# Two hybrid layers on one core: layer-zero weights multiplied out node by node, queries from the finished node

## The edit

The setup is replaced by a fifth lane, `fold`, whose stages stand once in the same sorted order, and by three groups of loads instead of two. Only the first node's weights, the columns and the first sequence are loaded ahead. The raw weights lie in buffers that layer one and its experts use later. Queries of all nodes are formed from the node with `wmq`; the folds for `wqq` and `woq` and their biases are gone, and the `node` stage moves from the side lane into the cell lane. The two transposes of the row maxima, each 128 by 4, become one of 128 by 8, and its ScalarE copy is 8 by 128 instead of 4 by 256. `START` and `PLACES` get new numbers for every stage of every engine. The diff, cut to its core:

```diff
-    CELL += [("values", "B", _c, 0), ("values", "B", _c, 1), ("out", "B", _c), ("post_b", _c), ("ctx", _c)]
-CELL += [("node", NODES - 1), ("end_y",), ("end_root",), ("end_apply",), ("end_scale",), ("end_x",)]
+    CELL += [("values", "B", _c, 0), ("values", "B", _c, 1), ("out", "B", _c), ("post_b", _c), ("ctx", _c), ("node", _c)]
+CELL += [("end_y",), ("end_root",), ("end_apply",), ("end_scale",), ("end_x",)]
 for _c in range(NODES):
-    SIDE += [("node", _c - 1)] if _c else []
     SIDE += [("k", _c), ("v", _c)]
+FOLD = []
+for _c in range(NODES):
+    FOLD += [("fold", _c), ("bias", _c)] + ([] if _c else [("table",)])
+FOLD += [("bias_end",), ("w12",), ("bias_ff",)] + [("dt_fold", _k) for _k in range(CH)] + [("consts",)]
+LANES = {"fold": FOLD, "cell": CELL, "side": SIDE, "raw": RAW, "one": LAYER1}
...
+            sp.dma_start(x_in[:, 0, :, :], t["x"][0].rearrange("(a p) d -> p a d", p=P)).then_inc(x_loaded.of(0), 16)
             for dst, src in first:
                 sp.dma_start(dst, src).then_inc(s_first, 16)
...
             pe.wait_ge(s_first, 16 * N_FIRST)
-            pe.wait_ge(s_memset, 1)
-            for c in range(NODES):
-                (eq, _), (ek, _), (ev, _) = PLAN[c]
-                o = setup_banks[n % len(setup_banks)]
-                setup([(o[:, 0:2 * P], raw_we_t[:, eq, :], raw_wq[:, c, :, :], True, True),
-                       (o[:, 2 * P:4 * P], raw_we_t[:, ek, :], raw_wk[:, c, :, :], True, True)], len(setup_banks))
...
-            pe.wait_ge(s_load, 16 * N_LOADS)
-            for c in range(NODES - 1):
-                pe.wait_ge(s_dve0, 2 * NODES)
-                o = ps[n % 2]
-                setup([(o[:, 0:2 * P], raw_weq_t[:, c, :], wmq[:, c + 1, :, :], True, True),
-                       (o[:, 2 * P:4 * P], raw_wo_t[:, c, :], wmq[:, c + 1, :, :], True, True)])
...
+            pe.wait_ge(s_memset, SETUP_POOL)
+            def fold(b, c):
+                (eq, _), (ek, _), (ev, _) = PLAN[c]
+                if c == 1:
+                    pe.wait_ge(s_more, 16 * N_MORE)
+                o = take(b, ("fold", c, 0))
+                pe.matmul(o[:, 0:2 * P], raw_we_t(eq), raw_wq[:, c, :, :], start=True, stop=True)
+                pe.matmul(o[:, 2 * P:4 * P], raw_we_t(ek), raw_wk[:, c, :, :], start=True, stop=True).then_inc(s_ps, 1)
+                o = take(b, ("fold", c, 1))
+                pe.matmul(o[:, 0:D], raw_we_t(ev), raw_wv[:, c, :], start=True, stop=True)
+                for i, (w, e) in enumerate(((raw_wq[:, c, 0, :], eq), (raw_wq[:, c, 1, :], eq), (raw_wk[:, c, 0, :], ek), (raw_wk[:, c, 1, :], ek), (raw_wv[:, c, :], ev))):
+                    mm = pe.matmul(o[:, D + i:D + i + 1], w, col("be", e), start=True, stop=True)
+                mm.then_inc(s_ps, 1)
...
+            def folded(b, c):
+                if b == 0:
+                    pe.wait_ge(*fold_done.at(b, 2 * c + 1))
             def queries(b, c):
-                node_input(b, c - 1 if c else 0)
+                node_input(b, c)
+                folded(b, c)
                 o = take(b, ("q", c))
-                if c:
-                    for g in range(2):
-                        pe.matmul(o[:, g * L:(g + 1) * L], wqq[:, c - 1, g, :], nt[:, b % 2, c - 1, :], start=(g == 0), stop=False)
-                    pe.wait_ge(*ctx_t_done.at(b, c - 1))
-                    for g in range(2):
-                        mm = pe.matmul(o[:, g * L:(g + 1) * L], woq[:, c - 1, g, :], ctx_bt[:, b % 2, :], start=False, stop=(g == 1))
...
+                for g in range(2):
+                    mm = pe.matmul(o[:, g * L:(g + 1) * L], wmq[:, c, g, :], nt[:, b % 2, c, :], start=True, stop=True)
                 mm.then_inc(s_ps, 1)
...
-                for qc in range(2):
-                    mm = pe.transpose(o[0:4, qc * P:(qc + 1) * P], rowmax[kind][:, side, k % 2, :, qc], ident[:, :])
-                mm.then_inc(s_ps, 1)
+                pe.transpose(o[0:8, 0:P], rowmax[kind][:, side, k % 2, :, :].rearrange("p h q -> p (h q)"), ident[:, :]).then_inc(s_ps, 1)
```

More of the change, by code:

```diff
@@ L84 @@
 LAYER1 += [("expert_y", EX - 1), ("store",)]
-LANES = {"cell": CELL, "side": SIDE, "raw": RAW, "one": LAYER1}
+FOLD = []
[3 more added lines that the diff above has]
+LANES = {"fold": FOLD, "cell": CELL, "side": SIDE, "raw": RAW, "one": LAYER1}
 ON = {
     "sync": "load rows t_rows a_write a_stack pos v_read o_write o_read weights store",
-    "tensor": "prep_t q k v max rows score values post_b post_a ctx node aproj values_a gather wo_y ab_t ff_y "
+    "tensor": "fold bias bias_end w12 bias_ff dt_fold table prep_t q k v max rows score values post_b post_a ctx node aproj values_a gather wo_y ab_t ff_y "
@@ L90 @@
               "z_t inproj bcdt state x2 h_t ffn ffn_out router expert expert_y",
-    "scalar": "prep_t q k v rows exp out ctx node aproj values_a gather ab_t "
+    "scalar": "table prep_t q k v rows exp out ctx node aproj values_a gather ab_t "
               "z_t inproj xc bcdt sp_u sp_z state h_t ffn ffn_t router expert",
-    "vector": "prep_stats prep_apply top post_b post_a end_y end_apply end_x wo_y wo_apply ff_y ff_apply "
+    "vector": "fold bias bias_end w12 bias_ff dt_fold consts prep_stats prep_apply top post_b post_a end_y end_apply end_x wo_y wo_apply ff_y ff_apply "
@@ L102 @@
-    "side": [1010, 25288, 49508, 73761, 98072, 122281, 146596, 170858],
-    "raw": [66, 24346, 48604, 72942, 97189, 121477, 145724, 170050],
-    "one": [13, 24300, 48573, 72877, 97147, 121436, 145708, 169948],
+    "fold": [450819, 482544, 555372, 587420, 656341, 774179, 822457, 943559],
+    "cell": [68, 24330, 48595, 72863, 97156, 121417, 145684, 169952],
+    "side": [1612, 26181, 50452, 74684, 99030, 123269, 147553, 171821],
+    "raw": [546, 24785, 49084, 73347, 97618, 121871, 146173, 170453],
@@ L105 @@
+    "one": [0, 24262, 48541, 72825, 97082, 121354, 145602, 169496],
 }
@@ new lines @@
+        "cell": [74476, 76471, 82872, 85100, 86383, 87361, 87673, 89908, 89918, 90875, 91190, 91504, 91995, 92601, 93747, 94917, 94918, 95231, 95251,
[4 rows of a table added]
+        "side": [77881, 83737, 90853, 92399, 96277, 96572, 100269, 101952, 106403, 107714, 111900, 112071],
+        "raw": [79916, 95134, 97493, 99019, 102341, 103415, 103422, 103433, 104019, 105214, 106945, 108323, 108333, 108800, 109512, 110593, 111546,
+            111921, 113606, 114224, 115328, 115827, 116136, 118468, 119364, 119622],
+        "one": [126594, 126927, 128183, 129258, 129551, 130934, 132380, 133383, 134291, 134374, 135537, 139780, 141507, 142796, 142801, 143600,
+            143755, 144498, 145453, 145469, 145492, 145883, 146243, 147203, 147414, 147417, 147488, 147507, 147813, 147932, 148000, 148719, 148722,
+            148723, 149101, 149465, 149736, 150498, 150809, 151260, 151715],
@@ L124 @@
     },
     "scalar": {
[L126 to L135, removed]
+        "fold": [-400129],
@@ new lines @@
+        "side": [79656, 84050, 90481, 91685, 96351, 97022, 102232, 103820, 106511, 107962, 111749, 111976],
+        "raw": [82053, 95173, 101190, 104318, 104319, 105241, 105773, 106634, 106691, 108813, 109041, 109922, 109935, 111215, 113259, 113973, 114209,
+            114865, 115887, 119224],
+        "one": [128889, 129048, 129279, 129331, 129813, 130351, 130950, 131221, 131352, 131535, 131951, 133881, 134819, 135789, 141057, 141277,
+            141291, 141685, 141756, 143646, 144763, 145201, 145926, 145935, 146517, 147687, 147783, 148031, 149056, 149490, 150662, 150663, 150787,
+            151496, 152155, 152792],
@@ L140 @@
+        "cell": [70430, 70438, 82158, 82565, 84331, 84470, 86780, 88867, 89039, 92086, 92101, 94310, 95100, 95107, 96061, 96159, 102229, 102657,
+            102849, 103988, 104195, 106156, 107204, 107223, 107777, 107779, 110526, 112034, 112084, 112933, 112947, 117083, 117723, 118145, 118562],
         "side": [],
[L141 to L145, removed]
+        "raw": [94010, 94043, 104257, 104544, 104553, 107144, 107160, 107162, 109993, 110079, 110081, 112293, 115447, 116365, 117121, 117452],
@@ L146 @@
+        "one": [122198, 122907, 122918, 123330, 127211, 127494, 127723, 129020, 129039, 129416, 129929, 130324, 130687, 131381, 132055, 132688,
+            134674, 134675, 135126, 136125, 136707, 137206, 138019, 138077, 138079, 139337, 140919, 140923, 141610, 142003, 142068, 142445, 142549,
+            142566, 143007, 143505, 144317, 144391, 145210, 145804, 146585, 146597, 146695, 146925, 147889, 150109, 150158, 150596, 150918, 151057,
+            151061, 151962, 151977],
     },
     "gpsimd": {
-        "cell": [69467, 110120, 111590],
+        "fold": [-345168],
@@ L149 @@
+        "cell": [66065, 108408, 109972],
         "side": [],
-        "raw": [90179, 106128, 108033, 108232, 114170],
-        "one": [119150, 120608, 120619, 121090, 121101, 121120, 122448, 122463, 122842, 122846, 122908, 123225, 126533, 128075, 129625],
+        "raw": [77268, 101053, 107016, 107307, 108969],
```

(146 more changed lines are left out.)

221 lines of the change are left out of this document (93 added, 128 removed), and 7 rows, old and new, of the table PLACES.

## What the kernel has to compute

```python
# cells of layer zero; D = 128, 8 heads, 6 nodes
for c in range(NUM_NOD):
    nsrc = min(c + 1, MAX_PREV)
    snode = c - nsrc
    eq, ek, ev = (lind + nsrc - 1, lind, lind + nsrc // 2)
    in_q, in_k, in_v = (c - 1, snode, snode + nsrc // 2)
    q = ew[c, 0] * (nodes[in_q] @ We[eq] + be[eq])
    k = ew[c, 1] * (nodes[in_k] @ We[ek] + be[ek])
    v = ew[c, 2] * (nodes[in_v] @ We[ev] + be[ev])
    o = _mha(q, k, v, Wq[c], Wk[c], Wv[c], Wo[c])   # projects, softmax, @ Wo
    nodes[c] = act_w[c] * o + q
    lind += nsrc
out = layernorm(nodes[5]) * ln_g + ln_b

xn = layernorm(x);  x = x + L0_attention(xn) + L0_cells(xn)      # 16 heads of 8, rel_bias
xn = layernorm(x);  x = x + L1_mamba_and_ffn(xn) + L1_experts(xn)  # 16 states; 8 experts, top 2
```

## Where the time went without the edit

| | before |
|---|---|
| time, median of 3 runs | 1613.3 us (1610.91 to 1619.73) |
| time of the profiled execution, and its span | 1612.63 us, 1610.8 us |
| TensorE matmuls busy | 1276.5 us (79%), 10896 instructions |
| VectorE busy | 1072.7 us (67%), 1757 instructions |
| ScalarE busy | 748.0 us (46%), 1420 instructions |
| GpSimd busy | 274.1 us (17%), 277 instructions |
| mean granted TensorE clock | 0.909 |
| chain that ended last, by engine | TensorE 54%, VectorE 20%, ScalarE 11%, issue 10% |

### Profiler output for the unedited kernel

One profiled execution on the slowest core, in us unless ns is written; L12 is line 12 of the kernel. 1 busy time (PEld: TensorE's weight loads), 2 busy tenths in 40 slices (PEclk: granted clock), 3 DMA queues, 4 the chain that ended last, 5 costly groups with the idle time before them and its releaser, 6 DMA issues.

```text
span 1610.8 us, 28689 instructions
## 1 busy us (share of the span) xinstructions
PE 1276.5 (79%) x10896; PEld 881.3 (55%) x10896; DVE 1072.7 (67%) x1757; ACT 748.0 (46%) x1420; POOL 274.1 (17%) x277
## 2 busy tenths in 40 slices
PE   6767786768897799778996899779977898678328
PEld 5434454435684468545763568446754676347217
DVE  2313335497759866896769776986689676966775
ACT  0133353455555454646445555655464544453322
POOL 0000002032101311131103210221113110221260
PEclk9769899889998899989998999989998999799659
DMA  5132001001210112011200121011201110102102
GB/s 201 17 57 28 11 5 37 1 7 45 54 55 4 50 38 70 5 50 34 59 19 10 45 50 57 2 51 38 69 5 50 37 55 18 40 8 66 43 0 69
DMA packets 108358, 62.98 MB, mean 39 GB/s; under 512 B 71168, under 2 KB 90144, under 8 KB 108096
## 3 DMA queue, kind: packets, MB, share of 16 engines
q1 hardware_dynamic: 108224, 61.15, 14.0%
HBM read 54.02 MB, written 6.59 MB: 38 GB/s over the span
## 4 chain that ended last, share of the span: by engine, by line
PE 54%; DVE 20%; ACT 11%; issue 10%; DMA 2%; POOL 1%; SPq 0%; DVEq 0%; ACTq 0%; POOLq 0%
PE strips L802 7%; PE strips L785 7%; PE attn_out L815 6%; PE ps L975 6%; DVE hb L1448 6%; PE ps L963 5%; ACT probs L1066 5%; DVE hb L1443 3%; PE attn_out L822 3%; DVE rowmax_B L1307 3%; PE ps L728 2%; PE ps L646 2%; PE ps L731 2%; DVE work L1417 2%; DMA w_e<-in_w_e 2%
## 5 line engine op out<-in xcount | busy, mean ns | idle before, releaser
L1066 ACT ACTIVATE probs<-strips 128x1024 f32<-128x1024 f32 x256 | 249.8, 1020 | 119.4 <-PE strips L802 119.4
L1307 DVE TENSOR_REDUCE rowmax_B<-strips 128x4 f32<-128x1024 f32 x192 | 225.9, 1218 | 90.5 <-PE strips L785 89.2
L802 PE MATMUL strips<-qs_b,ks_b 32*128 32x256 f32 x1536 | 117.5, 421 | 53.4 <-ACT probs L1066 47.4
L1448 DVE TENSOR_TENSOR_SCAN hb<-da,hb 128x1024 f32<-128x1024 f32 x64 | 157.9, 2467 | 2.2
L785 PE MATMUL strips<-ks_b,qs_b 32*128 32x256 f32 x1536 | 125.0, 444 | 35.1 <-ACT probs L1066 22.3
L1534 DVE SCALAR_TENSOR_TENSOR work<-hb,ps 128x512 f32<-128x512 f32 x128 | 87.0, 684 | 93.9 <-ACT hb L1192 92.8
L1192 ACT ACTIVATE hb<-ps 128x512 f32<-128x512 f32 x128 | 76.5, 597 | 127.9 <-PE ps L975 126.0
L975 PE MATMUL ps<-ze,w_e 128*128 128x256 f32 x512 | 128.5, 388 | 3.9 <-DVE work L1534 2.3
L963 PE MATMUL ps<-w_e,work 128*128 128x128 f32 x1024 | 125.0, 276 | 1.6 <-DVE work L1534 1.6
L963 PEld LDWEIGHTS ps<-w_e,work 128*128 128x128 f32 x1024 | 121.4, 192 | 8.5 <-issue 3.3
L1153 ACT ACTIVATE da<-gate,a_neg 128x255 f32<-128x255 f32 x256 | 107.7, 500 | 32.0 <-DVE hb L1448 27.7
(11 more groups left out here) (260 smaller groups left out, 2214.7 us busy)
## 6 DMA issues: line engine op xcount, KB each, us to landing
w_e<-in_w_e SPq DMA_DIRECT2D x128, 256.0 KB, 3.2
qs_a<-a_scr SPq DMA_DIRECT2D x8, 512.0 KB, 4.6
ks_a<-a_scr SPq DMA_DIRECT2D x8, 512.0 KB, 5.0
pos<-t_scr SPq DMA_DIRECT2D x8, 264.0 KB, 10.8
a_scr<-qkv_a SPq DMA_DIRECT2D x16, 128.0 KB, 3.6
qs_b<-maxrow_B SPq DMA_DIRECT2D x96, 4.0 KB
probs<-in_b_we_t SPq DMA_DIRECT2D x1, 1280.0 KB, 6.9
x_in<-in_x SPq DMA_DIRECT2D x8, 128.0 KB, 2.1
```

What stands on the lines that cost most here:

```text
L802: mm = pe.matmul(o, strip(ks, b, kind, g, j, kc * P, P), strip(qs, b, kind, g, j, 0, L), start=True, stop=True)
L1066: act.activation(probs[:, group % 2, 2 * i:2 * i + 2, :, :].rearrange("p h a b -> p (h a b)"), strips[i][:, :], ACT.Exp).then_inc(s_exp, 1)
L1307: dve.tensor_reduce(out=rowmax[kind][:, b % sides_n, k % 2, 2 * i:2 * i + 2, :], in_=strips[i][:, :].rearrange("p (h q t) -> p h q t", h=2 ...
L1448: dve.tensor_tensor_scan(flat_h, flat_a, flat_h, 0.0, ALU.mult, ALU.add).then_inc(scan_done.of(b), 1)
```

## Timing with the edit

New time over old: 0.9619, so faster.

The changed kernel takes 1551.82 us (median of 4 runs, 1542.1 to 1557.26) against 1612.47 us (4 runs, 1610.91 to 1619.73). The ratio is 0.9619, 95% interval 0.9589 to 0.9649: 60.7 us faster. The profiled execution took 1551.08 us, its span is 1549.3 us.

The account below looks back on a forecast made before the run. The prediction took the kernel's own setup to bound the start and TensorE as tightest engine in the steady stretch, other engines and waits also holding the chain. Sum: 1613 - 29 - 34 + 5 = 1555 us, between 1520 and 1592.

Parts of the forecast that it names:

- First query about 43 us earlier: At the start: the first projection needs only its node's weights, so queries begin at about 25 us instead of 68.82 us.
- Half of the 28 us of folds and small products: First sequence: five folds (22 us) and 6 us of small products; TensorE's idle third absorbs half, net gain about 29 us.
- Of 68 us of removed matmuls half would show: Steady stretch: 31 us of query matmuls and 37 us of transposes removed; half credited, 34 us, as other engines hold the chain.
- The hand-over from node to query mostly hidden: Each of 40 cells: query after node's matmuls and ScalarE copy adds about 1.25 us; mostly filled, a tenth charged, 5 us.
- the new order neutral: New instruction order: taken as neutral, with an uncertainty of some 20 us either way.
- strongest way to end slower: Chain of cells sets the pace: removed matmuls bring nothing, hand-overs cost 1.25 us each, order 25 us worse; about 1673 us.

## Looking back

### Why the time came out as it did, and where the prediction was right or wrong

The kernel became 60.7 us faster (1612.5 to 1551.8 us), mainly because the products of two weight matrices, called folds, no longer all stand ahead of the first sequence: four of six now lie between its stages. With only the fold stages put ahead again, in the same new order, the kernel took 1585.8 us: the overlap alone is worth 34.0 us. In the profiled runs, both at a clock of 0.894, it was 28.9 us. The whole path from before to after, by medians, each step a kernel that was run:

- the shorter setup and the fewer matmuls in the order of before, all folds ahead, queries formed from the attention's context alone and standing ahead of their node: 1596.8 us, 15.1 us less than the kernel before timed beside it;
- the query from the finished node, behind the node's matmuls and waiting for their copy, still in the old order: 1667.4 us, 70.6 us more;
- the new order: 1585.8 us, 81.6 us less;
- the folds laid between: 1551.8 us, 34.0 us less.

The order is no side matter: in the old one, as adapted here, the query from the finished node made the kernel slower than before.

The prediction of 1555 us missed the total by 3 us, and that is partly luck: it had the gain at the start too small by about 17 us and the gain behind it too large by about 13 us, and the two misses cancel.

- *First query about 43 us earlier.* Right: it went from 68.82 to 28.49 us, 40.3 us. Of these, 7.6 us come from the shorter setup, as the first query came at 61.19 us with all folds ahead. The forecast wanted it at about 25 us, with one fold ahead of it; its input was ready at 25.45 us, but the second node's fold stood ahead of it too, and it had to wait 3.0 us more.
- *Half of the 28 us of folds and small products would be paid on the first sequence's path, leaving a net 29 us at the start.* Mis-sized. From the first query to the first scan of layer one's states the changed kernel takes 253.3 us with four folds and the small products inside, and 253.2 us when all of them stand ahead: net, nothing is paid there. Only the second node's fold is paid in part, the 3.0 us ahead of the first query. The first scan came 45.7 us earlier than before, not 29. TensorE's idle third there was read rightly, but the half was a guess. The folds added 10.1 us to TensorE's busy time in that stretch, 188.5 against 178.4 us, while the granted clock was 0.89 against 0.86, so part of their price may have been given back by the clock. The fewer query matmuls help here too: with these issued twice the first scan came 11.9 us later.
- *Of 68 us of removed matmuls half would show, less 5 us for the hand-over: 29 us.* Mis-sized. From the first to the last scan the changed kernel gained 15.7 us. Putting the removed pieces back one at a time in the new order shows that "half of everything" was the wrong form: the 31 us of query matmuls cost 25.8 us when issued again (1577.6 us), the 37 us of transposes 3.5 us (1555.3 us), which the intervals do not separate from nothing. What stands in the serial chain of a cell pays nearly in full, what runs beside it pays nearly nothing. In the old order the fewer matmuls gave only 8.2 us between the scans (1222.0 to 1213.8 us). There the removed pair stood ahead of the wait for the context, so that part of it could run while the context was still being copied; how much cheaper that made it no run shows.
- *The hand-over from node to query mostly hidden, 5 us, and the new order neutral, within 20 us.* The sum of the two terms held, the split did not. From the old order without the hand-over to the new order with it, all folds ahead in both, the kernel went from 1596.8 to 1585.8 us: together they gave back 11.0 us, where the forecast had 5 us of cost. Apart, the hand-over costs 70.6 us in the old order, 1.8 us for each of 40 cells, more than the 1.25 us that the forecast's strongest way to end slower had charged, and the new order is worth 81.6 us. In the new order the wait for the node's copy cannot be measured: with the same matmuls and no such wait the kernel took 1579.6 us, against 1577.6 us with it. The forecast took the order and the hand-over as separate terms, and they are not.

What stays open is why putting the two pieces back costs more than the step from before to after gave. In the profiled runs, from first to last scan, the query matmuls added 18.1 us (1206.3 to 1224.4 us) and the transposes 9.7 us (to 1216.0 us, in the slowest of that kernel's four runs), 27.8 us in sum, where the step shows 15.7 us. The order differs, and so does the clock: from 400 to 1200 us TensorE was granted 0.90 to 0.91 in the changed kernel, where the kernel before had 0.95 to 0.97. Among the four runs of the changed kernel the time goes with the clock (1542.1 us at 0.904, 1557.3 us at 0.886), so the lower clock may hold the missing 12 us. That is argued, not isolated. The pair put back is not quite the pair that was removed either: it stands behind the wait for the node, the removed one stood ahead of the wait for the context. Two more things are not isolated. The old order was adapted by hand, each query put just ahead of its node's keys; another adaptation might cost less than 81.6 us. And the kernel with the folds ahead kept the other numbers of the new order, which were made for folds between; an order made for folds ahead might lose less than 34.0 us.

### What to carry to other kernels

Price a removed instruction by where it stands: one on the serial chain of a cell gave most of its time back here (25.8 of 31 us), one beside it next to nothing (3.5 of 37 us), even on the busiest engine. Setup that only later work needs belongs between the stages of a first pass in which the busiest engine still idles; here four of six folds cost nothing net. A change that lengthens a dependency must be judged together with its instruction order: the same stages took 1667 or 1586 us by order alone.

### What the runs showed of the hardware that was not expected

The changed kernel issues fewer matmuls in a stretch and was granted a lower clock. The windows of the kernel before and of the changed kernel (length, TensorE busy, clock, DMA share, GB/s):

```profile
800.00:1000.00 200.00, 173.70 (x1546) 0.97 0.14 39
```

```profile
800.00:1000.00 200.00, 168.43 (x1494) 0.91 0.12 33
```

Less busy time does not go with it everywhere: from 400 to 600 us TensorE was busy 175.45 us in the changed kernel at 0.91, and 172.23 us in the kernel before at 0.95. Nor do fewer matmuls explain it alone: with the folds ahead and otherwise the same stages the clock from 800 to 1000 us was 0.93. The cause is open. In the tail of the changed kernel two levels are seen:

```profile
1420.00:1440.00 20.00, 15.30 (x101) 13.67 (x100) 12.13 (x31) 6.35 (x11) 2.11 (x4) 1.00 0.31 101
...
1480.00:1500.00 20.00, 3.27 (x12) 2.04 (x12) 14.70 (x17) 1.70 (x4) 14.56 (x9) 0.50 0.00 0
```

TensorE at 15.30 us busy of 20 ran at 1.00, at 3.27 us of 20 at 0.50. The Trainium skill, "TensorE: Matmul & The Clock Gate", section "Part 1: The HAM clock gate", says that the clock has only these two states, 2.4 GHz when busy and 1.2 GHz when idle; the trace agrees at both ends. If a stretch has only these two levels, a mean of 0.91 is an estimate of 18% of it at half rate.

Moving the same 1024 row maxima costs ScalarE 257 ns as 8 by 128 and 363 ns as 4 by 256. The group with the 257 ns is L1078 above; that of the kernel before, from 400 to 1400 us, is

```profile
L1059 ACT ACTIVATE maxrow_B<-ps 4x256 f32<-4x256 f32 x69 | 25.1, 363 | 76.4 <-PE ps L793 75.7
```

The mean time of one score matmul of the cells (32x256, second pass) rose from 421 to 459 ns between the two kernels for the same work, while that of the other attention block's fell from 493 to 426 ns. The Trainium skill, "Perfetto Trace Analysis", section "Tensor Engine Instruction (MATMUL, LD_WEIGHTS)", says that the end of a matmul in the profile is estimated, not observed. No run here separates that from the clock. So what a change is worth was taken from times of whole runs and from when the scans start, and a sum of TensorE's busy time served only to say how much work was removed.
